# Output projection of a gated feed-forward layer: another order of the first group's Strassen products, h read by quarters, loads spread over more products

### What is the reference?

```python
def _L0_attn_ref(u, A_factors, W_b_rank, W_b_state, W_c_rank, W_c_model, D_vec):
    ...
    state = u @ W_b_rank @ W_b_state
    state = _apply_butterfly(state, A_factors)
    y = state @ W_c_rank @ W_c_model
    return y + D_vec * u
...
def bit_linear(x, w, b):
    gamma_x = jnp.clip(jnp.max(jnp.abs(x), axis=-1, keepdims=True), 1e-05, None)
    scale_x = 127.0 / gamma_x
    x_dq = jnp.clip(jnp.round(x * scale_x), -128.0, 127.0) / scale_x
    ...
    w_dq = jnp.clip(jnp.round(w / gamma_w), -1.0, 1.0) * gamma_w
    ...
    return jnp.einsum('bsd,hd->bsh', x_ste, w_ste) + b
gate = jax.nn.silu(bit_linear(x, gate_w, gate_b))
val = bit_linear(x, val_w, val_b)
return bit_linear(gate * val, out_w, out_b)
...
x = _layernorm(x + _L0_attn_ref(x, ...), axis=-1)
x = _layernorm(x + _L0_ffn_ref(x, ...), axis=-1)
```

### Which lines change?

In the first group the products go in the order A12, A11, A22, S2, S1, S3, S4, with token halves exchanged; each of the first three needs one quadrant of h, so h is loaded by quadrant for this group (four blocks of 256 tokens, again 512 KB). A22 opens a PSUM set of its own, so S3's result is added to two targets. Eight h buffers in place of four serve the first eight loads (the other four lie in the weight-staging tiles of the stage before), and seven loads are issued during the last job. For the later groups the h loads and sums are spread over the last five products of the group before and the first of their own. Two x1 loads move earlier, two later.

```diff
-PRODUCTS = ["A11", "A12", "S2", "S1", "S3", "S4", "A22"]
...
+BLOCK = dict(A11=B11, A12=B21, S2=T2, S1=T1, S3=T3, S4=B22, A22=T4)
+PRODUCTS = [["A12", "A11", "A22", "S2", "S1", "S3", "S4"]]
+PRODUCTS += [["A11", "A12", "S2", "S1", "S3", "S4", "A22"]] * (NG - 1)
+NPR = 7
+FRESH = [("A12", "A11", "A22", "S1")] + [("A11", "A12", "S1")] * (NG - 1)
...
+ROWS = [(1, 0)] + [(0, 1)] * (NG - 1)
...
+TARGETS = dict(A12=[(0, 0)], A11=[(0, 0)], S2=[(0, 1)], S1=[(1, 1)],
+               S3=[(1, 1)], S4=[(0, 1)], A22=[(1, 0)])
...
-        if _g == 0:
-            SLOTS[_g, 3] = _c1[:12]
-            SLOTS[_g, 4] = _c1[12:] + _c2[:8]
-            SLOTS[_g, 5] = _c2[8:]
-            SLOTS[_g, 6] = _sums + [(_n, "S4", i) for i in SUM4]
-        else:
-            SLOTS[_g, 1] = _c1[:8]
-            SLOTS[_g, 2] = _c1[8:]
-            SLOTS[_g, 3] = _c2[:8]
-            SLOTS[_g, 4] = _c2[8:]
-            SLOTS[_g, 5] = _sums
-            SLOTS[_g, 6] = [(_n, "S4", i) for i in SUM4]
-SLOTS[0, 2] = [(0, "S3", i) for i in SUM4]
-SLOTS[0, 3] = [(0, "S4", i) for i in SUM4] + SLOTS[0, 3]
...
+    if _g == 0:
+        SLOTS[0, 0] = quads_of(0, "A12", 8) + quads_of(0, "A11", 8)
+        SLOTS[0, 1] = quads_of(0, "A22", 8)
+        SLOTS[0, 2] = []
+        for _c in range(4):
+            SLOTS[0, 1 if _c < 2 else 2] += [
+                (0, "A21", 2 * _c), (0, "A21", 2 * _c + 1),
+                (0, "S1", _c), (0, "S2", _c)]
+        SLOTS[0, 3] = quads_of(0, "S3", 4) + quads_of(0, "S4", 4) + _c1[:4]
+        SLOTS[0, 4] = _c1[4:11]
+        SLOTS[0, 5] = _c1[11:] + _c2[:2]
+        SLOTS[0, 6] = _c2[2:10]
+    else:
+        SLOTS[_g, 0] = quads_of(_g, 2, 16)[10 if _g == 1 else 12:]
+        SLOTS[_g, 1] = [(_g, _q, _c) for _c in range(4) for _q in ("S1", "S2")]
+        SLOTS[_g, 2] = quads_of(_g, "S3", 4) + _c1[:3]
+        SLOTS[_g, 3] = quads_of(_g, "S4", 4) + _c1[3:8]
+        SLOTS[_g, 4] = _c1[8:14]
+        SLOTS[_g, 5] = _c1[14:] + _c2[:5]
+        SLOTS[_g, 6] = _c2[5:12]
...
     hs = [wst[i // 2][:, i % 2 * 1024:(i % 2 + 1) * 1024]
-          .rearrange("p (k t) -> p k t", t=512) for i in range(NHS)]
+          for i in range(NHS)]
+    hs += [oqb[i // 2][:, :, :].rearrange("p k d -> p (k d)").bitcast(F32)
+           [:, i % 2 * 1024:(i % 2 + 1) * 1024] for i in range(NHS)]
...
-                    if g == 0 and p == 0 and c == 2:
+                    if g == 0 and p == 0 and c <= 1:
+                        load_x1(c + 2)
+                    if g == 0 and p == 1 and c == 2:
                         e.wait_ge(v_shrow, 2)
-                    if g == 0 and p == 0 and c >= 2:
-                        load_x1(2 * c - 4)
-                        load_x1(2 * c - 3)
+                    if g == 0 and p == 1 and c >= 2:
+                        load_x1(c - 2)
...
         def take_z(g, p):
-            half, dh = TARGET[p]
+            quad = PRODUCTS[g][p]
             d = g * NPR + p
+            goals = TARGETS[quad]
+            if g == 0 and quad == "S3":
+                goals = goals + [(1, 0)]
...
         def load_hs(r):
-            g, half, i = RAWS[r]
-            k = 32 * (half - 1) + 2 * i
+            g, part, i = RAWS[r]
             if g == 0:
-                done = 1 + max(VORDER.index(k), VORDER.index(k + 1))
+                nk, nt = 4, 256
+                k = 32 * (int(part[2]) - 1) + 4 * i
+                t0 = 256 * ROWS[0][int(part[1]) - 1]
+                done = 1 + max(VORDER.index(k + n) for n in range(nk))
...
-            if r >= NHS:
+            if r >= 2 * NHS:
                 e.wait_ge(a_hq, r - NHS + 1)
...
-            if r >= 1 and r - 1 + NHS < len(RAWS):
+            if r >= NHS and r - 1 + NHS < len(RAWS):
                 load_hs(r - 1 + NHS)
...
-                e.wait_ge(v_wq, NJ)
-                for r in range(NHS):
+                for b in range(2):
+                    e.wait_ge(st_oq[b], 16 * (NH // 4))
+                e.wait_ge(v_wq, NJ - 2)
+                for r in range(2 * NHS - 1):
                     load_hs(r)
```

More of the change, by code:

```diff
@@ L85, with quads_of @@
+NPR = 7
[3 more added lines that the diff above has]
+               S3=[(1, 1)], S4=[(0, 1)], A22=[(1, 0)])
+def quads_of(g, quad, count):
+    return [(g, quad, i) for i in range(count)]
 SLOTS = {}
 for _g in range(NG):
[L87 to L93, removed]
-        if _g == 0:
-            SLOTS[_g, 3] = _c1[:12]
-            SLOTS[_g, 4] = _c1[12:] + _c2[:8]
-            SLOTS[_g, 5] = _c2[8:]
-            SLOTS[_g, 6] = _sums + [(_n, "S4", i) for i in SUM4]
-        else:
-            SLOTS[_g, 1] = _c1[:8]
-            SLOTS[_g, 2] = _c1[8:]
-            SLOTS[_g, 3] = _c2[:8]
-            SLOTS[_g, 4] = _c2[8:]
-            SLOTS[_g, 5] = _sums
-            SLOTS[_g, 6] = [(_n, "S4", i) for i in SUM4]
@@ L106 @@
-SLOTS[0, 2] = [(0, "S3", i) for i in SUM4]
-SLOTS[0, 3] = [(0, "S4", i) for i in SUM4] + SLOTS[0, 3]
-STEPS = list(FIRST)
+    _n = _g + 1
+    _c1 = quads_of(_n, 1, 16) if _n < NG else []
+    _c2 = quads_of(_n, 2, 16) if _n < NG else []
+    if _g == 0:
[18 more added lines that the diff above has]
+        SLOTS[_g, 6] = _c2[5:12]
@@ L109 @@
+STEPS = []
 for _g in range(NG):
@@ L111, with raw_of @@
         STEPS += SLOTS[_g, _p]
-RAWS = [x for x in STEPS if x[1] in (1, 2)]
-SUMS = [x for x in STEPS if x[1] not in (1, 2)]
+SUMMED = ("S1", "S2", "S3", "S4")
+RAWS = [x for x in STEPS if x[1] not in SUMMED]
+SUMS = [x for x in STEPS if x[1] in SUMMED]
 NRAW = {x: n + 1 for n, x in enumerate(RAWS)}
 NSUM = {x: n + 1 for n, x in enumerate(SUMS)}
+def raw_of(g, quad, kt):
+    if g == 0:
+        return NRAW[0, quad, kt // 4]
+    return NRAW[g, int(quad[2]), kt // 2]
 HOME = [dict(A11=0, A12=1, S2=2, S1=3, A21=4, S3=4, S4=5, A22=6, F=7)]
@@ L239, in build_program @@
     owb += [third("owb2", [128, 8, 1024], FP8)[:, :, :]]
-    zb = [wst[2], wst[3], habs, zb_]
+    zb = [habs, zb_, wst[2], wst[3]]
     shrow = park
@@ L277, in build_program @@
     d_ow = sems("d_ow", NOW)
-    d_hs = sems("d_hs", NHS)
+    d_hs = sems("d_hs", 2 * NHS)
     d_x1 = sems("d_x1", NZ)
@@ L362, in slot_count, with hs_slot, hs_count, ow_block @@
         return 16 * (i // n + 1)
+    def hs_slot(r):
+        return NHS + r if r < NHS else r % NHS
+    def hs_count(r):
+        return 16 if r < NHS else 16 * (r // NHS)
+    def ow_block(w):
+        g, p = divmod(w // 4, NPR)
+        return BLOCK[PRODUCTS[g][p]]
     NPA = NH
@@ L470, in load_ow @@
             e.dma_start(owb[w % NOW],
-                        oq_scr[b:b + 8, :, w // 4 % NPR, :]
+                        oq_scr[b:b + 8, :, ow_block(w), :]
                         .rearrange("b p d -> p b d")
@@ L678, in pe @@
         for g in range(NG):
-            for p, quad in enumerate(PRODUCTS):
+            for p, quad in enumerate(PRODUCTS[g]):
                 d = g * NPR + p
@@ L685, in pe @@
                     e.wait_ge(v_z, d - 1)
-                fresh = quad in ("A11", "A12", "S1")
+                fresh = quad in FRESH[g]
                 a = hq[HOME[g][quad]]
@@ L696, in pe @@
                     e.wait_ge(d_ow[w % NOW], slot_count(w, NOW))
-                    if quad not in ("A11", "A12", "A22"):
+                    if quad in SUMMED:
                         e.wait_ge(v_sum4, NSUM[g, quad, c])
@@ L700, in pe @@
                         kt = 8 * c + k
-                        if quad in ("A11", "A12", "A22") and k % 2 == 0:
-                            e.wait_ge(a_hq, NRAW[g, int(quad[2]), kt // 2])
+                        if quad not in SUMMED and k % 2 == 0:
+                            e.wait_ge(a_hq, raw_of(g, quad, kt))
                         for t in range(2):
@@ L1007, in scale_h @@
         def scale_h(r):
-            g, half, i = RAWS[r]
[L1009 to L1012, removed]
+            g, part, i = RAWS[r]
+            e.wait_ge(d_hs[hs_slot(r)], hs_count(r))
+            t0 = g * 512
+            if g == 0:
+                t0 = 256 * ROWS[0][int(part[1]) - 1]
+            nt = 256 if g == 0 else 512
+            x = hs[hs_slot(r)].rearrange("p (k t) -> p k t", t=nt)
+            e.tensor_tensor(x.bitcast(I32), x,
+                            shrow[:, t0:t0 + nt].unsqueeze(1)
+                            .to_broadcast([128, 1024 // nt, nt]), ALU.mult
                             ).then_inc(v_hs, 1)
@@ L1016, in make @@
             g, what, i = step
-            if what in (1, 2):
+            if what not in SUMMED:
                 scale_h(NRAW[step] - 1)
@@ L1024, in make @@
                               "S4": ("A12", "S2", ALU.subtract)}[what]
-            e.wait_ge(a_hq, max(NRAW[g, int(q[2]), 4 * i + 3]
+            e.wait_ge(a_hq, max(raw_of(g, q, 8 * i + 7)
                                 for q in (one, other) if q[0] == "A"))
@@ L1031, in make @@
                             ).then_inc(v_sum4, 1)
-        TARGET = [(0, 0), (0, 0), (0, 1), (1, 1), (1, 1), (0, 1), (1, 0)]
         def take_z(g, p):
-            half, dh = TARGET[p]
```

(71 more changed lines are left out.)

### What does the profiler show before the change?

How to read it: one execution, slowest core, us unless ns; L and a number is a source line. 1 busy time by engine, 2 the same in 40 slices (tenths; PEclk the granted TensorE clock), 3 DMA queues, 4 the chain that set the end, 5 groups by cost and what they waited for, 6 DMA issues and landing times.

```text
span 3069.0 us, 32770 instructions; the slowest of 8 cores (3031.7 to 3069.0 us)
## 1 busy us (share of the span) xinstructions
PE 2843.7 (93%) x12748; PEld 1295.4 (42%) x12748; DVE 1473.5 (48%) x1178; ACT 1264.6 (41%) x1126; POOL 72.5 (2%) x20
## 2 busy tenths in 40 slices
PE   6788699998999999999999998999779889989998
PEld 2444344443444444444444443444324334434443
DVE  4455422222445444444587867887554634334101
ACT  3666466665454444444344444544322322122101
POOL 0222100000000000000000000000000000000000
PEclk8777599999999999999999999999989989999999
DMA  7999799999777777777698888995878898697754
GB/s 241 319 319 310 238 304 320 326 322 303 229 248 248 246 263 249 249 259 237 205 321 289 291 271 272 314 295 190 247 247 254 247 308 278 208 292 234 224 188 151
DMA packets 238664, 809.85 MB, mean 264 GB/s; under 512 B 14128, under 2 KB 129136, under 8 KB 166128
## 3 DMA queue, kind: packets, MB, share of 16 engines
q1 hardware_dynamic: 203696, 740.65, 74.6%
q10 hardware_dynamic: 34816, 67.12, 7.1%
HBM read 648.33 MB, written 159.38 MB: 263 GB/s over the span
## 4 chain that ended last, share of the span: by engine, by line
PE 60%; DMA 23%; DVE 7%; DVEq 4%; issue 3%; ACT 1%; SPq 1%; POOL 0%; ACTq 0%; POOLq 0%
PE pA L670 19%; PE pB L670 19%; PE pA L706 9%; PE pB L706 8%; DMA wst<-h_scr 5%; DMA wst<-gw 3%; DMA park<-sg_scr 2%; DMA hb<-vw 2%; DMA os<-ow 2%; DMA sg_scr<-park 2%; DMA sg_scr<-sg 2%; DMA os<-oq_scr 2%; DMA os<-vw 2%; PE pB L563 2%; DVEq L876 1%
## 5 line engine op out<-in xcount | busy, mean ns | idle before, releaser
L670 PE MATMUL pA<-X,wq 128*128 128x512 bf16 x4096 | 895.8, 379 | 14.5 <-DVE sg L919 8.7
L670 PE MATMUL pB<-X,wq 128*128 128x512 bf16 x4096 | 899.6, 380 | 9.5 <-DVE sg L919 8.8
L670 PEld LDWEIGHTS pA<-X,wq 128*128 128x128 bf16 x4096 | 400.6, 98 | 499.5 <-issue 18.3
L670 PEld LDWEIGHTS pB<-X,wq 128*128 128x128 bf16 x4096 | 401.7, 98 | 496.3 <-issue 17.1
L706 PE MATMUL pB<-os,hq 128*128 128x512 fp8e4 x1216 | 279.0, 390 | 40.3 <-ACT hq L1196 22.2
L1196 ACT ACTIVATE hq<-wst 128x512 f16<-128x512 int32 x256 | 146.8, 621 | 378.9 <-DVE wst L1010 375.7
L706 PE MATMUL pA<-os,hq 128*128 128x512 fp8e4 x1184 | 268.2, 387 | 25.4 <-ACT hq L1196 17.2
L1235 ACT ACTIVATE habs<-hb 128x2048 f32<-128x2048 f32 x63 | 120.2, 1908 | 388.3 <-DVE hmax L894 216.2
L1159 ACT ACTIVATE wst<-wst,cols 128x2048 int32<-128x2048 f32 x128 | 254.0, 1987 | 19.6 <-DVEq L834 17.7
L1010 DVE TENSOR_TENSOR wst<-wst,park 128x1024 int32<-128x1024 f32 x128 | 154.8, 1224 | 207.3 <-DMA wst<-h_scr 206.0
L1172 ACT ACTIVATE os<-os,cols 128x2048 int32<-128x2048 f32 x64 | 128.0, 2002 | 269.2 <-DMA os<-ow 269.2
(11 more groups left out here) (138 smaller groups left out, 1789.2 us busy)
## 6 DMA issues: line engine op xcount, KB each, us to landing
os<-ow SPq DMA_DIRECT2D x128, 1024.0 KB, 10.8
wst<-gw SPq DMA_DIRECT2D x124, 1024.0 KB, 12.8
os<-oq_scr SPq DMA_DIRECT2D x75, 1024.0 KB, 8.2
wst<-vw SPq DMA_DIRECT2D x64, 1024.0 KB, 9.5
h_scr<-hb SPq DMA_DIRECT2D x64, 1024.0 KB, 11.4
wst<-h_scr ACTq DMA_DIRECT2D x128, 512.0 KB, 7.8
owb<-oq_scr SPq DMA_DIRECT2D x37, 1024.0 KB, 8.0
os<-vw SPq DMA_DIRECT2D x32, 1024.0 KB, 16.8
```

The source lines that it names most:

```text
L670: mm = e.matmul(ps[:, n * 512:(n + 1) * 512], wq[j % NWQ][:, k, :], X[:, k, n * 512:(n + 1) * 512], start=(k == 0), stop=(k == NK - 1))
```

### How long did it take before?

| what | value |
|---|---|
| median of three runs | 3068.3 us (3059.11 to 3423.63) |
| span of the profiled execution, slowest core | 3069.0 us (cores 3031.7 to 3069.0) |
| TensorE matmul busy | 2843.7 us, 93% |
| VectorE / ScalarE busy | 1473.5 us, 48% / 1264.6 us, 41% |
| DMA | 809.85 MB, mean 264 GB/s |
| chain that ended last | TensorE 60%, DMA 23%, VectorE 7% |
| wait of the products (L706) for rounded h (L1196) | 22.2 us on pB, 17.2 us on pA |
| mean granted TensorE clock, slowest core | 0.947 |

### What was predicted before the run?

The prediction took the stage to be bound by TensorE where its data are there; gains of 38 us (first group) and 20 us (later groups) made 58 off 3068, giving 3010 us, range 2984 to 3042.

### Faster or slower?

The kernel now needs 1.2% less time.

The changed kernel takes 3023.8 us (median of four runs, 3019.94 to 3047.46); the kernel before, run beside it, 3066.6 us. The ratio is 0.988, with a 95% interval of 0.985 to 0.9911: some 37 us less by the ratio, 43 by the medians. The prediction was 3010 us, in a range of 2984 to 3042 us.

A forecast was written before the change was run, and what follows sets the result against it.

The forecast's parts named there:

- the first group loses 26 us over seven undisturbed products, in place of 64, a gain of 38: First group after the last job: 26 us lost to idle or slow TensorE in place of 64, gaining 38 us.
- The 12 us named for filling and scales: First group: about 12 us of its remaining 26 us loss would go to filling and scales.
- The 14 us named for x1 loads: First group: 14 us of its remaining loss, for 4.2 MB of x1 travelling in the same stretch.
- the limit that the forecast had priced: First three products: each needs 8.4 MB of h and weights, 27 us at 309 GB/s, as long as the product.
- the later groups gain 20 us: Groups after the first: 25 us lost in place of 45, a gain of 20 us.
- a store that holds up weight loads: Second product of later groups: an output store took 17.6 us on the chain and held up weight loads behind it.
- 32 h loads over some three products: Later groups' load stretch before the change: asked for more than 309 GB/s; now seven loads a product, none in the second.
- The price that the forecast named: First product of a later group: four to six h loads now share it with stores and x1.
- seven loads are under way before the last job ends: Start of the first group: seven loads already under way before the last job ends; no separate cost given.
- The strongest way to the other side: Late normalisation holds SyncE's queue 20 us at three borders; later groups lose 80 us, quarter loads eat the rest: about 3075 us.
- Quarter loads in pieces of 1 KB: Loads of h: in the adverse case, slow enough to eat the rest of the gain, giving about 3075 us.

### Why was the prediction right, and where it was off?

The time fell from 3066.6 to 3023.8 us (ratio 0.988, interval 0.985 to 0.9911). A fall of 58 us to 3010 was forecast, in a range that holds the measured time; that it would stay within 2% was given a chance of 0.52, and so it did. The fall is 37 to 43 us, about two thirds to three quarters of the forecast. Durations here are means over the eight cores of one profile of each kernel; a second profile of the changed kernel differed by 8.5 us over all products.

**The main cause is that the first product no longer waits for half of h, and that the loads beside the borders of the later groups no longer ask for more than the DMA engines give.** From the end of the last job to the end of the second product it took 109.8 us before and takes 66.2 now; the second and third groups went from 221.3 and 210.0 us to 205.6 and 202.2. Each half was run without the other: the new first group with the old distribution of later loads gave a ratio of 0.9949, the new distribution with the old first group 0.9936; their product, 0.9885, is the ratio of the whole. In the first group TensorE's waits for rounded h fell from 39.4 to 4.4 us, slowest core of each. It is not the three more early loads that make the first product short: with four instead of seven the product took 35.8 us against 35.7. The other parts of the new first group (order, quarters of h, eight buffers, moved x1 loads) were not run apart from each other.

**Forecast: the first group loses 26 us over seven undisturbed products, in place of 64, a gain of 38. Mis-sized.** Over the cores it had lost 252.0 - 193.4 = 58.6 us, not 64, which was the slowest core's figure; and it now loses 224.5 - 193.4 = 31.1. The gain is 27.5 us. So 5.4 of the missing 10.5 us lie in the start, and 5.1 in what is lost now. The 12 us named for filling and scales were about right: the first two products lose 11.0. The 14 us named for x1 loads were too few for what stands there: the third product's stretch takes 45.6 us, 18.0 too many, and the fourth 29.8, 2.2 too many. Part of that is DMA at some 300 GB/s, the limit that the forecast had priced. But it had priced h for the first three products only, 4.2 MB each, while the 4.2 MB of A21, which the fourth product needs, travel in the same stretch: on the slowest core 31 of the group's 32 loads of h had been issued when the fourth product began. At 298 GB/s those 4.2 MB are 14 us of DMA time, an estimate. The other part is an order: the fourth product needs a PSUM set that VectorE empties only after four scaling steps on A21, each of which waits for a load, and four sums. The forecast didn't name it. With those steps moved behind the emptying and nothing else, the stretch fell to 37.0 us, the first group to 215.4, and the time to 0.9827 of the kernel before (median 3014.8 us).

**Forecast: the later groups gain 20 us. Near in sum (21.9 us), and the step that it named, a store that holds up weight loads, is what the traces show.** The 20 us were taken and not worked out, so that they come so near is partly luck. The forecast's picture of 32 h loads over some three products fits only those for the second group; for the third and fourth they had been eight a product over four products. With 4.2 MB of weights a product that asks for 8.4 MB in 27.6 us, 304 GB/s (an estimate), before any x1 load or store. The long stretch had been the third product of the second and third groups, 43.8 and 43.5 us as means of the cores. Its weight loads stand in SyncE's program behind x1 loads, and these wait for output stores. SyncE's waits for stores (L459 before, L491 now) from 2400 us on, slowest core, the kernel before first:

```profile
SPq L459 <- DMA out<-habs: 23.6, 3, 10.1
SPq L459 <- DMA out<-zb: 2.4, 2, 1.3
...
SPq L491 <- DMA out<-wst: 7.5, 3, 2.9
SPq L491 <- DMA out<-habs: 1.1, 1, 1.1
```

On the cores such waits add up to 18.3 to 27.6 us before and to 8.5 to 15.2 now, and the two stretches are 29.4 and 29.8 us. The second and third products of the second group had 21.3 MB moved beside them before and 16.7 now, weights included (estimates, 71 us at 300 GB/s and 57 at 293), and 16.6 MB is what 300 GB/s move in two undisturbed products. Whether the smaller load or the new order of VectorE's steps did more was not run apart. The price that the forecast named, h loads in the first product of a group beside stores and x1 loads, is there too: the third group's first product grew from 27.6 to 34.0 us, the fourth group's from 27.6 to 29.3. The Trainium skill, "DMA: Bandwidth & Descriptors", in the section "Anatomy of one DMA — SWDGE (gpsimd) path", says that DMA engines do not wait on semaphores, but that the wait happens on the issuing sequencer ahead of dispatch. The trace of the kernel before agrees on SyncE's queue: the wait of 10.1 us for a store stands there as SyncE's own, and the weight load next in the program is issued behind it.

At the first border the changed kernel shows another thing. SyncE's timeline, slowest core:

```profile
2417.83 1.80 SPq L502 DMA_DIRECT2D owb<-oq_scr  x1
2420.76 6.85 SPq L492 DMA_DIRECT2D habs<-x_scr  x1
2427.70 0.40 SPq L502 DMA_DIRECT2D os<-oq_scr  x1
2428.19 10.30 SPq L492 DMA_DIRECT2D zb<-x_scr  x1
2442.78 0.36 SPq L502 DMA_DIRECT2D os<-oq_scr  x1
```

L502 loads weights, L492 x1. Here the wait for a store is 1.1 us; it is the issuing of the two x1 loads itself that holds the queue for 6.85 and 10.30 us, with the DMA engines at a share of 0.97. The first product of that group takes 36.8 us on the mean of the cores, hardly less than the 39.2 of before.

**Forecast: seven loads are under way before the last job ends, at no cost. Wrong, 5.9 us.** The sum has no term for issuing three more loads than before. ScalarE issues seven in 7.2 us (2.55 and 4.63; the four of before took 2.30) ahead of the absolute values on which the transposes within the last job wait, and that job grew from 14.9 to 20.7 us. With the last three issued after the second absolute value it took 14.85 us again. The Trainium skill, same page, section "Issuing engines are not separate DMA queues", calls the sequencer's time to initiate a DMA usually small relative to the DMA itself. The trace agrees, with 0.64 us for each of four loads (2.55 / 4) and 1.54 us for each of the three behind them (4.63 / 3) against medians of 7.1 and 9.0 us from issue to landing. Small or not, it stood on the path.

**The strongest way to the other side,** late normalisation holding SyncE's queue for 20 us at every border (which would make 25 + 60 = 85 us; the forecast wrote 80), did not come as a loss: the fourth group takes 195.0 us against 193.4, and the second and third are shorter than before. The queue was held for 17.2 us at the first border of the slowest core (6.85 and 10.30) and for 10.8 at the second (6.40 and 4.35), but by the issuing of x1 loads and not by late normalisation. What is still slow at the borders is the first product, 36.8 us in the second group and 34.0 in the third. Quarter loads in pieces of 1 KB moved at 297 to 300 GB/s, so they cost nothing that can be told: pieces of 2 KB had moved at 296 to 309 GB/s, with the DMA engines as full.

**The sum.** Forecast 38 + 20 = 58. Measured, means of the cores: 27.5 + 21.9 - 5.9 = 43.5; with the second profile of the changed kernel it is 35.1, and the ratio of the times stands for 37. What was missing is 10.5 us in the first group and 5.9 in the last job, against 1.9 more in the later groups. What stays open is how much of the remaining 31 us of the first group is owed to the DMA limit alone: no run with less data in that stretch was made. Nor was the piece size of the loads (256 tokens and not 512) tried alone.

### What carries over to other kernels?

When loads start a stage, order the products so that the first needs the least data, and price the products behind it by the DMA rate: in this kernel the first two gained 44 us and the next five gave 16 back. Count among the data also what is loaded in that stretch for a product behind it. In an engine's program order, put the emptying of PSUM ahead of steps that wait for loads (9 us here), and count the issue of a load as work of the engine that issues it, above all when another engine waits for its next result (6 us here). Spreading loads so that their sum with the steady traffic doesn't exceed the measured rate was worth as much here as the reordering: alone it gave a ratio of 0.9936, the reordering alone 0.9949. Before two profiles are compared to within 5 us, take one kernel's profile twice.

### What did the runs show of the hardware?

Back-to-back issues of 512 KB loads on ScalarE's queue took 0.64 us each for the first four and 1.54 us each for the next three in the changed kernel; issued some 4 us after the first four, the same three took 0.51 us each (1.54 / 3). On SyncE's queue the issue of a 1 MB x1 load took 6.85 and 10.30 us with the DMA engines at a share of 0.97, that of a 1 MB weight load between the two 0.40 us; why they differ isn't shown. Loads in rows of 1 KB moved at 297 to 300 GB/s while the DMA engines were full (2200 to 2290 us); with those of 2 KB the kernel before moved 297, 309 and 296 GB/s in three stretches of 30 us at a share of 0.97 to 1.01 (2340 to 2430 us), so no cost of the smaller pieces shows. And after a wait of TensorE the granted clock was lower: 0.79 as a mean over the 30 us from 2260 on, with a wait of 5.14 us and most of one of 9.69 in them, between the levels of 1.2 and 2.4 GHz. The 32 matmuls behind the 5.14 us took 9.78 us, where 32 at full clock take 7.07; that wait of 5 us thus cost 8.
